# A two-layer graph and expert network on one core: slot registers read in parts, and 16 repeated TensorE products behind each slot plan

## The edit

Of the 42 slots, the first 28 (AHEAD) are read into registers before the loop, and the other 14 one by one at the end of steps 4 to 17 (LATER), on SyncE, ScalarE and TensorE. TensorE starts its loop before it reads the two flags. Behind the product that replicates the plan, it makes 16 more products (KEEP) of float32 with 512 columns, whose result nobody reads. In layer 1, ScalarE makes one Silu of one column behind the gate's exponential.

```diff
+    AHEAD, LATER = 28, 4
+    KEEP = 16
...
-        def all_slots(table, kind, largest):
-            half = MAIN // 2
-            return window(table, kind, 0, 0, half, largest) + window(table, kind, half, 0, MAIN - half, largest)
+        def first_slots(table, kind, largest):
+            half = AHEAD // 2
+            return [*window(table, kind, 0, 0, half, largest), *window(table, kind, half, 0, AHEAD - half, largest)]
+
+        def next_slot(held, table, kind, s, largest):
+            if LATER <= s < LATER + MAIN - AHEAD:
+                held.extend(window(table, kind, AHEAD + s - LATER, 0, 1, largest))
...
# SyncE, at the end of a step; and ahead of the loop
+                    next_slot(rows, slot_row, ENG.SP, s, E * RUN - P)
-                run_slots(step, 0, all_slots(slot_row, ENG.SP, E * RUN - P))
+                run_slots(step, 0, first_slots(slot_row, ENG.SP, E * RUN - P))
...
# ScalarE, gap_exponent(l)
                 nc.scalar.activation(gap[:], gap[:], ACT.Exp).then_inc(gap_exp[l], 1)
+                if l == 1:
+                    nc.scalar.activation(adjT[:, 3, 0:1], gcn_b[:, 0:1], ACT.Silu)
                 load_runs(act, ENG.Activation, l, range(E // 2, E))
...
# ScalarE, first_up_weights(l), and at the end of a step of either layer
-                half = MAIN // 2
+                half = AHEAD // 2
-                return held + window(slot_expert, ENG.Activation, half, 0, MAIN - half, E - 1)
+                return [*held, *window(slot_expert, ENG.Activation, half, 0, AHEAD - half, E - 1)]
+                next_slot(experts, slot_expert, ENG.Activation, s, E - 1)
...
# TensorE, replicate_plan(l)
                 T.matmul(bank[5][:, 0:2 * SLOTS], ones[:], by_slot, start=True,
                          stop=True).then_inc(plan_turned, 1)
+                for _ in range(KEEP):
+                    T.matmul(bank[4][:], gcn_w[:], adjT[:, NT - 1, 0:GW], start=True, stop=True)
...
# TensorE, the loop over the slots
+                    next_slot(experts, slot_expert, ENG.PE, s, E - 1)
                 pe.wait_ge(slots_known[l], 1)
                 pe.wait_ge(down_w_in[l], 16)
+                run_slots(step, DOWN, first_slots(slot_expert, ENG.PE, E - 1))
                 if l == 0:
                     held_flag.append(pe.value_load(flag[0:1, 0:1], min_val=0, max_val=N))
                 more.append(is_beyond(pe))
-                run_slots(step, DOWN, all_slots(slot_expert, ENG.PE, E - 1))
```

## The program it belongs to

```python
x = x + _L1_gnn_ref(_layernorm(x), adj, adj, ...)
# _L1_ffn_ref, on the normalised x
logits = jnp.einsum('bsd,de->bse', x, gate_w) + gate_b
probs = jax.nn.softmax(logits, axis=-1)
top_probs, top_idx = jax.lax.top_k(probs, 2)
...
hidden = jax.nn.silu(h1) * h2                       # h1, h2: 128 -> 256, per expert
expert_out = jnp.einsum('bsed,edo->bseo', hidden, w3)
return jnp.einsum('bseo,bse->bso', expert_out, dispatch)
```

## Baseline

| | before |
|---|---|
| median of 3 runs | 416.39 us (415.64 to 416.73) |
| the profiled execution | 415.74 us, its span 414.0 us |
| mean granted clock of TensorE | 0.881 |
| busy in the span: PE, DVE, ACT, POOL | 310.2, 271.9, 187.0, 207.3 us |

### Its profile

How to read it: one execution, slowest core, us unless ns; L and a number is a source line. 1 busy time by engine, 2 the same in 40 slices (tenths; PEclk the granted TensorE clock), 3 DMA queues, 4 the chain that set the end, 5 groups by cost and what they waited for, 6 DMA issues and landing times. The chain is left out here.

```text
span 414.0 us, 7165 instructions
## 1 busy us (share of the span) xinstructions
PE 310.2 (75%) x1823; PEld 236.1 (57%) x1824; DVE 271.9 (66%) x1022; ACT 187.0 (45%) x420; POOL 207.3 (50%) x286
## 2 busy tenths in 40 slices
PE   3778999999942089898943998999941199999900
PEld 3665566547831088686741444446731199999800
DVE  4899884254787969788538897355887145555416
ACT  4789685452310049787752335524200044444400
POOL 3365164037747327777764331117767146766620
PEclk9989999999985569999985899999975599999955
DMA  8978562501103857675341039001168777887445
GB/s 277 424 310 329 203 212 73 141 0 47 52 26 93 123 145 199 192 199 166 89 142 66 0 109 299 0 0 39 54 172 197 157 238 259 265 269 260 151 147 162
DMA packets 50619, 65.05 MB, mean 157 GB/s; under 512 B 7348, under 2 KB 38497, under 8 KB 48528
## 3 DMA queue, kind: packets, MB, share of 16 engines
q1 hardware_dynamic: 31440, 38.51, 29.2%
q10 hardware_dynamic: 14400, 17.59, 14.0%
q0 software_dynamic: 4736, 8.47, 6.8%
HBM read 41.89 MB, written 12.94 MB: 132 GB/s over the span
## 5 line engine op out<-in xcount | busy, mean ns | idle before, releaser
L534 POOL DMA_INDIRECT expert_out<-slot_out,early x84 | 85.1, 1013 | 57.9 <-DVE early L1184 28.2
L1461 PE MATMUL bank<-adjT,xagg 128*128 128x512 f32 (+1 forms) x272 | 98.1, 501 | 0.6 <-ACT xagg L830 0.6
L520 POOL DMA_INDIRECT dispatched<-xmoe,pos x64 | 62.3, 974 | 30.7 <-issue 18.3
L1461 PEld LDWEIGHTS bank<-adjT,xagg 128*128 128x128 f32 x272 | 49.2, 192 | 27.0 <-issue 23.0
L1365 PEld LDWEIGHTS bank<-ident,region 128*128 128x128 f32 x256 | 33.6, 156 | 28.0 <-issue 24.1
L1365 PE MATMUL bank<-ident,region 128*128 128x128 f32 x256 | 37.6, 298 | 14.6 <-DMA region<-in_adj_dram 8.4
L1490 PE MATMUL bank<-slotT,adjT 128*128 128x128 f32 x336 | 45.7, 280 | 0.0
L1105 DVE SCALAR_TENSOR_TENSOR adjT<-adjT 128x512 f32<-128x512 f32 x64 | 42.0, 685 | 2.4 <-POOL shift L582 2.3
L715 ACT ACTIVATE adjT<-adjT 128x512 f32<-128x512 f32 x64 | 38.6, 626 | 8.1 <-DVE adjT L1105 7.4
L1490 PEld LDWEIGHTS bank<-slotT,adjT 128*128 128x128 f32 x336 | 42.1, 197 | 0.1
L948 DVE TENSOR_SCALAR_CACHE_REDUCE hbuf<-region 128x2048 bf16<-128x2048 f32 x16 | 36.5, 2279 | 8.0 <-DMA region<-in_adj_dram 7.3
(11 more groups left out here) (174 smaller groups left out, 508.9 us busy)
## 6 DMA issues: line engine op xcount, KB each, us to landing
region<-in_adj_dram SPq DMA_DIRECT2D x16, 1024.0 KB, 6.1
adjT<-region ACTq DMA_DIRECT2D x42, 256.0 KB
slot_in<-dispatched SPq DMA_DIRECT2D x84, 65.0 KB
region<-in_L_ffn_w_dram ACTq DMA_DIRECT2D x42, 128.0 KB
region<-in_L_ffn_w_dram SPq DMA_DIRECT2D x2, 2048.0 KB, 11.4
adjT<-expert_out SPq DMA_DIRECT2D x4, 512.0 KB, 5.5
region<-expert_out SPq DMA_DIRECT2D x3, 512.0 KB, 6.6
expert_out<-slot_out,early POOLq DMA_INDIRECT x84, 3.1
```

What stands on the lines that cost most here:

```text
L520: G.indirect_dma_start(out=dispatched, out_offset=bass.IndirectOffsetOnAxis(ap=pos[:, k, t:t + 1], axis=0), in_=xmoe[:, t, :], in_offset=N ...
L534: G.indirect_dma_start(out=expert_out, out_offset=bass.IndirectOffsetOnAxis(ap=early[:, s:s + 1], axis=0), in_=slot_out[:, h, :], in_offse ...
L1461: product = T.matmul(sum_bank(u), xagg[:, j, :], adjT[:, j, t0 * P:(t0 + n) * P], start=(j == 0), stop=last)
```

## Measured

The edit cost 1.1% of the run time.

The changed kernel takes 420.89 us (median of 9 runs, 419.46 to 424.84), the kernel before 415.5 us (414.23 to 418.71). The ratio is 1.0112, with a 95% interval of 1.0084 to 1.014: slower, by about 4.7 us as the ratio has it and by 5.4 us between the medians. The profiled execution took 421.8 us, its span is 420.0 us, against 415.74 and 414.0 before.

A forecast was written before the change was run, and what follows sets the result against it. Products overrunning TensorE's wait for first rows, then register reads, were to delay each layer: 5.3 + 5.9 + two thirds of 8.8 - 4 + 1, about 14 us at most, taken as 12, hence 428.4 us, range 419 to 436.

The forecast's parts named there:

- The main cause: Ahead of each layer's slots: the 16 added products do not fit TensorE's wait for rows, 11.57 and 11.05 us.
- The delay: First slot of each layer: products take 16.9 us, so it starts 5.3 and 5.9 us later.
- The register reads: TensorE's 28 reads behind the products: up to 4.4 us later a layer, two thirds of 8.8 us counted.
- The clock's return: First slots of each layer: they start at full clock instead of about 4 us at half, gaining some 2 us a layer.
- Reads inside the loop: TensorE's full loop: fourteen single reads may cost a few tenths each, counted as 1 us in all.
- The way to the other side: Products with unchanged weights run well below 0.93 us and end before the rows: 413.4 us; chance of faster 0.10.
- The early Silu: ScalarE: takes a table load out of a place that half-speed products hide now; counted as nothing.

## Looking back

### Why the prediction was right in direction and wrong in size

The forecast was 428.4 us, 12 us more than before; the measured 420.89 us is 5.4 more by the medians and 4.7 by the ratio.

**The main cause, as forecast.** The change is slower because the 16 products of each layer do not fit into the time in which TensorE waits for the first slot's rows (11.6 and 11.1 us). They last 16.8 and 15.6 us, and the first slot's turn starts right behind them, 4.9 and 4.2 us later than before. Without the products the kernel took 416.22 us (ratio 1.003) in place of 420.89 (1.0112); with 24 in place of 16 it took 434.52 us (1.0453), 14.2 us more for 16 more products in all, close to their full price of 0.86 us each at full clock.

**The delay: nearly right.** The prediction let the products end 16.9 us behind the plan and delay the first slots by 5.3 and 5.9 us, 11.2 in all. It was 9.1 us. In layer 0 two misses nearly cancel, which is luck: the clock rose later than the 4 us taken (5.6 us after the products began it was still at half), and a product at full clock was cheaper (0.86, not 0.93 us). In layer 1 the clock rose earlier.

**The register reads: the step that failed.** Behind the products stand TensorE's 28 register reads, priced at 4.4 us a layer. "If TensorE's queue gets to them only when the products are nearly through, each layer starts up to 4.4 us later still; I expect most of this." This put two thirds of 8.8 us, 5.9 us, into the sum, about half of what was forecast. It was nothing: in the changed kernel the first turn has no idle time before it at all, and with the products put into the kernel before, where all 42 registers and the flags are read behind them, 0.50 and 0.20 us were left. TensorE's sequencer went on to the reads while the products ran. The Trainium skill, in "TensorE: Matmul & The Clock Gate", in the table at its start, gives TensorE's queue a depth of 64 instructions; by that rule the 64 records of 16 products (32 products' records and 32 weight loads) just find room, and the trace agrees in that the reads cost nothing. It does not test the number: with 24 products, 96 records, the first turn had no idle time before it either.

**The clock's return: right in kind, mis-sized.** The prediction took 2 us a layer, 4 in all, for first slots that no longer run at half clock. In the 4 us behind the first turns the granted clock was 0.50 and 0.64 before and 1.00 in the changed kernel, and the step from first turn to first return became 1.2 and 1.4 us shorter, 2.6 in all; with 11 products, also at full clock, it was 2.6 again. By the last returns 3.1 us of the delay are recovered (4.9 to 3.15 us in layer 0, 4.2 to 2.87 in layer 1).

**Reads inside the loop: 1 us taken, nothing seen on TensorE.** A slot takes 1.45 us in layer 1 in both kernels, also in the steps that read a register. Layer 0, whose pace varies from slot to slot, does not show it either way.

Taken together: 9.1 of delay less 3.1 recovered is the 6.0 us that the two traces show between the plans and the last returns, and the medians differ by 5.4. The forecast's terms add up to 14.1, of which it took 12. Without the reads the same terms give 11.2 - 4 + 1, or about 8 us: the reads are the larger part of the miss, and the rest is 2 us of delay and 1 of reads in the loop taken too high, less about 1 us of clock.

**The way to the other side did not come.** It was said that the products, since they repeat their weights, might run well below 0.93 us and leave 4 us of clock as a gain. They took 0.86 us. Even where they ended in time the gain was not there: with 8 products the kernel took 416.64 us (ratio 1.0016), since TensorE idled 3.4 us between the products and the first row in layer 0, and the granted clock was back at 0.53 in the 5 us in which the slots began.

**The early Silu: counted nothing, and the trace agrees.** In the kernel before, the table load of 1.28 us starts at 330.43 us, and ScalarE's first activation behind it, at 332.20, still waited 0.48 us for TensorE. No run leaves the Silu out alone.

**What the prediction had not seen.** The smaller number of first reads lets ScalarE send the weights of slots 2 and 3 about 2 us earlier in layer 1, beside the first rows. Without products the second slot's turn then came 2.1 us behind the first and no longer together with it. With ScalarE's reads put back, that gap was 0.88 us and the ratio 0.9984 in place of 1.003 (the intervals just overlap, and ScalarE's single reads in the loop went with it). In "DMA: Bandwidth & Descriptors", section "Issuing engines are not separate DMA queues", the Trainium skill says that transfers of different engines run on the same 16 DMA engines and interleave; the traces agree in that the second slot's turn waited 1.60 us for its 65 KB of rows where 2 x 256 KB of weights were under way beside them. With 16 products this costs nothing, because TensorE is late anyway: its first two turns follow each other within 0.38 us.

What stays open: the products alone, in the kernel before, took 423.27 us (ratio 1.0205, 4 runs), more than the whole change (1.0112). In its trace two slots of layer 1 waited for rows that came late, but the span is the same 420.0 us as in the changed kernel's; so no run shows what the difference is.

### What to carry to other kernels

Work put into a wait to keep an engine's clock up must end when the awaited data come: 16 products cost their overrun, 8 left a gap in which the clock fell again, and 11, which ended at the rows in layer 0 and 1 us behind them in layer 1, kept the full clock (ratio 0.9983, not certain to be a gain). With no products and ScalarE's reads put back the ratio was 0.9984, so no gain in time from such work is shown here. What can be won is small, about 1.3 us a layer by the traces, and the fitting window is narrow. Price such work at the clock that it will find at its start, and judge it by the first useful instruction behind it, not by the mean clock. Moving register reads moves the transfers that the same engine issues behind them: look at what they then run beside.

### What the runs showed of the hardware

- The granted clock fell back while TensorE waited a few us. With 8 products it was 1.00 from 140 to 145 us; TensorE idled for 3.41 us, and 145 to 150 us had 0.53. In layer 1, idle times of 2.08 and 1.57 us, one record between them, were followed by 0.71.
- The time to full clock under the same work differed: 134.4 to 140 us had 0.50 throughout in the changed kernel's layer 0, while in layer 1, where the products began at 321.17, the stretch from 324 to 328 had 0.94.
- Register reads placed behind the 64 matmul and weight-load records of 16 products left TensorE idle for 0 to 0.5 us (28 reads in the changed kernel, 42 and the flags with the products put into the kernel before), although ScalarE needed 3.4 us for about 22 of them. What a read costs TensorE itself was not measured.
- A float32 product of 128 x 512 is two records of 0.43 us each at full clock and 0.85 at half; the same 0.43 us stand between weight loads where each product has its own weights.
